# The second feed-forward's norm, fronts, logits and routing for two batches, placed in the attention's last periods

**Profiler page.** One profiled execution on the slowest core, in us unless ns is written; L12 is line 12 of the kernel. 1 busy time (PEld: TensorE's weight loads), 2 busy tenths in 40 slices (PEclk: granted clock), 3 DMA queues, 4 the chain that ended last, 5 costly groups with the idle time before them and its releaser, 6 DMA issues.

```text
span 1349.2 us, 21617 instructions
## 1 busy us (share of the span) xinstructions
PE 1273.4 (94%) x7858; PEld 796.0 (59%) x7858; DVE 823.9 (61%) x1352; ACT 614.0 (46%) x917; POOL 883.1 (65%) x652
## 2 busy tenths in 40 slices
PE   5999997699999999999999999999999983999998
PEld 3666664456666565656565656566666542666665
DVE  6656646776666666666666766666666522665632
ACT  3443432345455545455545455554545431433422
POOL 0533445578888887888788887888788830343343
PEclk9999999799999999999999999999999995999999
DMA  5343031123232332232332323232323210332140
GB/s 159 126 173 127 15 112 31 32 44 70 52 70 55 66 60 61 64 57 59 62 72 50 72 49 72 49 72 49 72 53 68 57 19 14 126 134 73 69 149 16
DMA packets 118680, 95.39 MB, mean 71 GB/s; under 512 B 75760, under 2 KB 85008, under 8 KB 118320
## 3 DMA queue, kind: packets, MB, share of 16 engines
q1 hardware_dynamic: 118576, 94.01, 28.0%
HBM read 57.53 MB, written 2.88 MB: 45 GB/s over the span
## 4 chain that ended last, share of the span: by engine, by line
PE 86%; DVE 6%; issue 3%; ACT 2%; DMA 2%; POOL 1%; SPq 0%; DVEq 0%; ACTq 0%; POOLq 0%
PE banks L965 17%; PE banks L431 13%; PE banks L948 13%; PE banks L442 9%; PE banks L980 7%; PE banks L924 6%; PE banks L889 6%; PE banks L953 4%; PE banks L989 4%; PE banks L908 3%; PE banks L931 1%; DVE neg_max L1110 1%; PE banks L393 1%; PE banks L386 1%; DMA rec_d<-rec_c 1%
## 5 line engine op out<-in xcount | busy, mean ns | idle before, releaser
L1110 DVE TENSOR_REDUCE neg_max<-banks 128x2 f32<-128x1024 f32 x256 | 313.3, 1224 | 105.6 <-PE banks L924 99.7
L1046 ACT ACTIVATE work<-banks 128x1024 f32<-128x1024 f32 x256 | 250.4, 1025 | 171.2 <-PE banks L953 171.2
L1194 POOL TENSOR_TENSOR turn<-turn,side_turned 128x512 f32<-128x512 f32 x128 | 160.7, 1277 | 131.8 <-DMA side_turned<-side 131.8
L965 PE MATMUL banks<-work 128*64 128x512 f32 x1024 | 234.6, 600 | 0.0
L544 ACT ACTIVATE o_t<-banks 128x512 f32<-128x512 f32 x160 | 95.4, 596 | 196.0 <-PE banks L431 193.2
L1188 POOL TENSOR_TENSOR turn<-turn,fenc 128x512 f32<-128x512 f32 x128 | 161.8, 1287 | 16.0 <-DVE side L1103 12.3
L1199 POOL TENSOR_TENSOR qk_l<-turn,qk_h 128x512 fp32r<-128x512 f32 x128 | 162.0, 1288 | 2.3 <-ACT qk_h L1051 2.3
L1204 POOL TENSOR_TENSOR work<-work 128x1024 f32<-128x1024 f32 x64 | 152.8, 2388 | 6.7 <-PE banks L965 6.7
L965 PEld LDWEIGHTS banks<-work 128*64 128x64 f32 x1024 | 68.0, 137 | 133.7 <-issue 111.3
L734 POOL TENSOR_TENSOR turn<-turn,work 128x512 f32<-128x512 f32 x56 | 72.3, 1293 | 99.4 <-DVE turn L670 99.4
L924 PE MATMUL banks<-qk_h 64*128 64x512 f32 x512 | 117.7, 454 | 11.3 <-DVE neg_max L1110 8.3
(11 more groups left out here) (162 smaller groups left out, 2301.2 us busy)
## 6 DMA issues: line engine op xcount, KB each, us to landing
work<-share SPq DMA_DIRECT2D x32, 1024.0 KB, 9.2
side_turned<-side SPq DMA_DIRECT2D x256, 128.0 KB, 3.1
rec_all<-rec_d SPq DMA_DIRECT2D x128, 128.0 KB, 3.1
x_tok<-in_x SPq DMA_DIRECT2D x8, 256.0 KB, 6.3
out<-x_tok SPq DMA_DIRECT2D x8, 256.0 KB, 9.2
work<-in_w_gate_up SPq DMA_DIRECT2D x1, 1280.0 KB, 7.3
work<-in_w_qk SPq DMA_DIRECT2D x1, 1024.0 KB, 7.8
den_d<-den_rows SPq DMA_DIRECT2D x64, 4.0 KB
```

The lines of the kernel that those rows point to most:

```text
L965: ins = nc.tensor.matmul(O[OWN[h], :], v_all[:, kt, n * DH:(n + 1) * DH], pt[:, g % 2, kt, h * T:(h + 1) * T], start=(kt == 0), stop=(kt = ...
L1046: nc.scalar.activation(pt[:, g % 2, kt, :], S[kt].rearrange("p h q -> p (h q)"), ACT.Exp, scale=QSCALE).then_inc(s["probs"], 1)
L1110: nc.vector.tensor_reduce(neg_max[:, g % 2, qt::DH], M2, AX.X, ALU.max, negate=True).then_inc(s["maxes"], 1)
L1194: nc.gpsimd.tensor_tensor(turn[:, g % 2, part], turn[:, g % 2, part], side_turned[:, part], ALU.add).then_inc(done, 1)
```

**Timings so far.**

| what | before |
|---|---|
| median of three runs | 1348.82 us |
| the profiled execution's own time | 1350.99 us |
| span of the profiled execution | 1349.2 us |
| TensorE (PE) busy | 1273.4 us, 94% |
| VectorE, ScalarE, GpSimd busy | 823.9, 614.0, 883.1 us |
| TensorE in the chain that ended last | 86% |
| PE busy, 1095 to 1105 us | 9.26 of 10 us, granted clock 1.00 |
| PE busy, 1105 to 1115 us | 4.01 of 10 us, granted clock 0.92 |
| PE busy, 1115 to 1125 us | 2.07 of 10 us, granted clock 0.50 |
| PE busy, 1125 to 1135 us | 2.08 of 10 us, granted clock 0.50 |
| PE busy, 1135 to 1150 us | 10.92 of 15 us, granted clock 0.59 |
| PE busy, 1150 to 1175 us | 22.86 of 25 us, granted clock 1.00 |

**Computes.**

```python
x = x + 0.5 * ffn(layernorm(x))
x = x + attn(layernorm(x))          # 16 heads of 64, rotary and Fourier terms on q and k
x = x + 0.5 * ffn(layernorm(x))

# ffn, for every token:
scores = softmax(x @ gate_w.T)                       # 8 experts
topk_w, topk_idx = top_k(scores, 2)                  # normalised, cut by a capacity per expert
comb = zeros(N, 8).at[token, topk_idx].add(topk_w * keep)
y  = sum over e of comb[:, e] * ((silu(x @ we_gate[e].T) * (x @ we_up[e].T)) @ we_down[e].T)
sh = (silu(x @ ws_gate.T) * (x @ ws_up.T)) @ ws_down.T      # 2 shared groups
```

**Patch.** For the second feed-forward, the norm of the first two batches goes into the attention's periods 54 to 57, the tokens into period 61, the fronts into 62, logits and most of the routing into 63. The attention's three trailing periods go: the out projections, reciprocals and residuals of the last three pairs stand behind units 0, 1, 5, 6 and 9 of the feed-forward. On SyncE the store of the first shares stands behind the denominators of the last pair, and the last pair's reciprocals behind the share loads of the first batch. Some tiles and banks change place, and the second two batches' steps come two units later. The core of the diff:

```diff
-FIRST_POSITIONS_AT, FIRST_SHARES_AT = 3, 4
+JOIN_NORM_AT = {54: range(0, 4), 55: range(4, 8), 56: range(8, 12), 57: range(12, 16)}
+JOIN_TOKENS_AT, JOIN_FRONTS_AT, JOIN_LOGITS_AT = 61, 62, 63
...
+            y_f, log_t = rec_all[:, 0, :], side[:, 0] if last else rec_all[:, 1, :]
+            act_g = turn[:, 0] if last else o_t
+            hid_first, hid_later = (joined_first, joined_later) if last else (alone_first, alone_later)
+            first_shift = 4 if last else 2
+            first_positions, first_shares = (0, 1) if last else (3, 4)
+            first_route = {0: range(22, 24)} if last else FIRST_ROUTE_AT
...
-            def after_attention(eng):
-                if last:
-                    eng.wait_ge(att["y_done"], att["ys"])
...
                     if i == first_of(b):
                         at_least(pe, s["y_copied"], b - 1)
+                        if b == 1:
+                            pe.wait_ge(s["rows_ready"], 1)
...
+                    if last:
+                        att["tensor"](pe, i)
+
+                if ahead == "fronts":
+                    for b in range(CB):
+                        front(b)
+                elif ahead == "logits":
+                    logits_t(0)
+                elif ahead == "turn":
+                    turn_logits(0)
+                if ahead:
+                    return
                 if not last:
...
+                if ahead == "tokens":
+                    tokens(0)
+                elif ahead == "high":
+                    for b in range(CB):
+                        x_high(b)
+                elif ahead == "logits":
+                    copy_logits(0)
+                elif ahead == "exps":
+                    exponentials(0)
+                if ahead:
+                    return
...
+                def norm_first(stages):
+                    for n in stages:
+                        if n == 0:
+                            routed.mark(nc.vector.memset(count[:], 0.0))
+                            routed.mark(nc.vector.memset(count_b[:], 0.0))
+                        norm(n, 0)
+
+                steps.eng = routed.eng = dve
+                if ahead in JOIN_NORM_AT:
+                    norm_first(JOIN_NORM_AT[ahead])
+                elif ahead == "tokens":
+                    first_tokens()
+                elif ahead == "low":
+                    for b in range(CB):
+                        x_low(b)
+                elif ahead == "route":
+                    for n in range(22):
+                        route(n, 0)
+                if ahead:
+                    return
...
-                after_attention(sp)
                 for c in range(CHUNKS):
                     share_out(c)
+                    if last and c == 0:
+                        sp.wait_ge(att["den_ps"], att["ys"])
                     for b in range(CB * c, CB * (c + 1)):
                         share_in(b)
+                        if last and b == 0:
+                            att["sync"](sp, True)
                         if last and b >= 3:
                             store(b - 3)
...
+                    if p == JOIN_LOGITS_AT:
+                        ffn2["tensor"](pe, "logits")
                     if exists(last):
                         for kt in range(TT):
                             apply_v(last, kt)
+                    if p == JOIN_LOGITS_AT:
+                        ffn2["tensor"](pe, "turn")
                     if exists(nxt):
                         turn_maxima(nxt, p)
+                    if p == JOIN_FRONTS_AT:
+                        ffn2["tensor"](pe, "fronts")
...
+                if tail is None:
+                    pe.wait_ge(ffn1["x_done"], B)
+                    for p in PERIODS:
+                        period(p)
+                    for kt in range(TT):
+                        apply_v(N - 1, kt)
+                elif tail == 0:
+                    project_out(N - 3, N)
+                    denominators(N - 1, N)
+                elif tail == 5:
+                    project_out(N - 2, N)
+                elif tail == 9:
+                    project_out(N - 1, N)
...
+                    if p == JOIN_TOKENS_AT:
+                        ffn2["scalar"](act, "tokens")
+                    if p == JOIN_FRONTS_AT:
+                        ffn2["scalar"](act, "high")
+                    if p == JOIN_LOGITS_AT:
+                        ffn2["scalar"](act, "logits")
...
+                    if p == JOIN_LOGITS_AT:
+                        ffn2["scalar"](act, "exps")
+
+                if tail is None:
+                    for p in PERIODS:
+                        period(p)
+                    copy_o(N - 1)
+                elif tail == 0:
+                    copy_den(N - 1)
...
+                    if p in JOIN_NORM_AT:
+                        ffn2["vector"](dve, p)
+                    if p == JOIN_TOKENS_AT:
+                        ffn2["vector"](dve, "tokens")
+                    if p == JOIN_FRONTS_AT:
+                        ffn2["vector"](dve, "low")
...
+                    if p == JOIN_LOGITS_AT:
+                        ffn2["vector"](dve, "route")
...
+                if tail is None:
+                    dve.wait_ge(ffn1["x_done"], B)
+                    for p in PERIODS:
+                        period(p)
+                elif tail == 1:
+                    reciprocals(N - 2)
+                    residual(N - 3)
+                elif tail == 5:
+                    reciprocals(N - 1)
+                elif tail == 6:
+                    residual(N - 2)
+                elif tail == 9:
+                    residual(N - 1)
...
                 pool.wait_ge(ffn1["x_done"], B)
                 for p in PERIODS:
                     period(p)
-
-            def sync(sp):
+                normalise(N - 3)
+                first_sum(N - 1)
+                normalise(N - 2)
+                normalise(N - 1)
...
+                if tail:
+                    reciprocals_out(N - 1)
+                    reciprocals_in(N - 1)
+                    return
...
                         turn_partitions(p + 3)
                     if exists(p - 1):
                         den_in(p - 1)
+                reciprocals_out(N - 2)
+                reciprocals_in(N - 2)
+                den_in(N - 1)
```

More of the change, by code:

```diff
@@ L46 @@
 REST_AT = 1
-FIRST_SHIFT = 2
 TOKENS_AT, FRONT_AT = (4, 5), (6, 7)
@@ L151, in macaron @@
         side_turned = sb("side_turned", [P, QK, T])
-        act_g = o_t[:, 0:2, :]
         route_room = side_turned[:].rearrange("p q t -> p (q t)")
@@ L168, in macaron @@
         fourier_s, fproj_s = turn[0:NF, 0, 0, :], turn[0:NF, 0, 1, 0:P]
-        hid_later = [turn[:, 1, 0], turn[:, 1, 1], o_raw[:, 0], o_raw[:, 1]]
-        hid_first = [work[:, n * T:(n + 1) * T] for n in range(6)] + hid_later
+        alone_later = [turn[:, 1, 0], turn[:, 1, 1], o_raw[:, 0], o_raw[:, 1]]
+        alone_first = [work[:, n * T:(n + 1) * T] for n in range(6)] + alone_later
+        joined_later = [o_raw[:, 0], o_raw[:, 1], turn[:, 1, 0], turn[:, 1, 1]]
+        joined_first = [work[:, n * T:(n + 1) * T] for n in range(8)] + joined_later[2:]
         xn2 = [xn, sb("xn_odd", [P, TT, D])]
@@ L321, in ffn, with logits_bank, small_bank, logits_ps @@
             XT, LP = bank[6], bank[7]
[L322 to L325, removed]
+            y_f, log_t = rec_all[:, 0, :], side[:, 0] if last else rec_all[:, 1, :]
[4 more added lines that the diff above has]
+            first_route = {0: range(22, 24)} if last else FIRST_ROUTE_AT
             step_sem, route_sem = dve_step[tag], sem(f"{tag}_route_step")
+            steps, routed = Steps(None, step_sem), Steps(None, route_sem)
             N = len(UNITS)
+            def logits_bank(c):
+                return bank[4] if last and c == 0 else XT
+            def small_bank(c):
+                return bank[5] if last and c == 0 else LP
+            def logits_ps(c):
+                return small_bank(c)[:, 0:2 * CT * E].rearrange("p (t b a e) -> p b t a e", b=CB, a=2, e=E)
+            def pos_ps(c):
+                return small_bank(c)[:, 0:CT * E]
+            def rows_ps(c):
+                return small_bank(c)[0:CT * E, 2 * CT * E:2 * CT * E + P]
             def at_least(eng, sem_, n):
@@ L334, in chunk @@
                 c = i // WINDOW + 1
-                return c, i % WINDOW - (FIRST_SHIFT if c == 1 else 0)
+                return c, i % WINDOW - (first_shift if c == 1 else 0)
             def experts(i):
@@ L355, in front_ps @@
             def front_ps(b):
-                return bank[5] if b == 1 else XT
+                return bank[5] if b == 1 else bank[4] if last and b == 0 else XT
             def in_sets(b):
@@ L369, in batch_at, with pe @@
                 return CB * c + at.index(q) if c < CHUNKS and q in at else None
-            def after_attention(eng):
-                if last:
-                    eng.wait_ge(att["y_done"], att["ys"])
-            def pe(pe):
+            def pe(pe, ahead=None):
```

(103 more changed lines are left out.)

**Estimate beforehand.** Nothing saturates; a serial hand-over between attention and second feed-forward sets the time. First unit 34 us earlier, 29 after some 5 come back, less 4 for a second chain and 1 for added steps: 24 us gained, 1324.5 us, range 1317 to 1334.

**Effect.** About level: a run takes 0.34% more time than it did.

The changed kernel takes 1351.31 us (median of 11 runs, 1348.95 to 1357.71) against 1347.2 us for the kernel before, measured beside it. The ratio is 1.0034, 95% interval 1.0018 to 1.0051: 4 us slower, where a gain of 24 us was forecast.

A forecast was written before the change was run, and what follows sets the result against it.

The forecast's parts named there:

- the steps added to the attention's periods: Norm, fronts and logits put under attention periods: the added steps there were to cost about 1 us.
- near 1109.5: Start of the second feed-forward's first unit: 3 us of TensorE work and hand-overs left ahead, so 34 us earlier.
- a serial chain through SyncE, GpSimd and VectorE: Behind the first unit: late shares store and pair 63's normalising make TensorE wait; about 4 us lost.
- 26 to 28: GpSimd's first weighting, in us behind the first unit; 21.2 us before the change.
- The range's upper end: 1334 us: share loads slowing the last reciprocals, leaving a gain of perhaps 15 us.
- The hole of 37.0 us: TensorE mostly waiting from 1106.44 to 1143.47, between last apply_v and first gate matmul; about 3 us to be left.
- the out projections and denominators between the units: The last ones, moved between feed-forward units, come back as some 5 us, cutting the 34 us to 29 us.
- before the eleventh unit: In the second feed-forward: TensorE waits for the first weighting before its tenth or eleventh unit, about 4 us lost.
- The strongest way to no gain: In-order queues put two round trips (20 us) and shares (9.6 us) end to end: near 1349 us; slower 0.03.
- the range's lower end of 1317: Fastest whole-kernel time in the range, in us, explained by a gain of 28 without TensorE's wait for the first weighting.
- the gain of 28: Whole kernel: gain in us if TensorE did not wait before its tenth or eleventh unit.

**Why the prediction was wrong.**

**The main cause.** The layer norm's small steps on VectorE were put where GpSimd runs its long instructions. There a step on 8 numbers a partition waited up to 2.4 us for a GpSimd instruction to end, and with it the attention's rotary products and TensorE. The four attention periods with the norm took 15.2 us longer. With the same steps moved to where GpSimd pauses they cost 3.4 us, and the kernel took 1342.07 us, 0.9946 of the kernel before; with GpSimd's sum of two key tiles taken out of those periods instead they cost 5.9 us, and it took 1343.78 us, 0.9967. So by these two runs 9 to 12 of the 15.2 us go with the wait for GpSimd, and taking most of it away is enough to turn the slower kernel into a faster one. The Trainium skill states the mechanism, in "SBUF — State Buffer", section "Who interferes with whom": VectorE and GpSimd share a pair of SBUF ports as an exclusive lock; a VectorE instruction with two inputs in SBUF contends for it with a GpSimd instruction that reads SBUF, one in a two-port mode with GpSimd in any case, and whoever issues first keeps it while the other blocks. The trace agrees: each stretched step of the norm ends 0.02 to 0.03 us after a GpSimd instruction.

**The step that failed.** The forecast put the steps added to the attention's periods at about 1 us; they cost 19.2 us: 15.2 in the norm's four periods, 2.1 in the period with the tokens (14.1 us after, 12.0 before), 1.9 in the rest. It gave no reason for the 1 us. In the old place the norm took some 5 us in a row, about 0.17 us a step, with GpSimd idle; 1 us supposes that it keeps this length and fits into VectorE's gaps. The trace of before did show otherwise: in the attention's own norm a step on 28 numbers a partition took 1.28 us and ended at 257.93, where GpSimd's pair of instructions ended at 257.88.

```profile
255.33 2.55 POOL L1199 TENSOR_TENSOR qk_l<-turn,qk_h 128x512 fp32r<-128x512 f32 x2 [0.96 <-ACT qk_h L1051]
...
256.65 1.28 DVE L273 TENSOR_TENSOR nt<-mv 128x28 f32<-128x28 f32 x1
```

With these 19.2 us the first unit of the feed-forward began at 1122.84 instead of near 1109.5, and not 34 but 20.6 us earlier than before.

**The second miss, a size.** The forecast said that a serial chain through SyncE, GpSimd and VectorE, from the last pairs' denominators to GpSimd's first weighting of a unit by its shares, would take part of the gain back. That was right, but its price of 4 us was too small: behind the first unit TensorE waited 1.88 us for the routing and 2.06 and 10.81 us for the last two pairs' normalised outputs, and the first weighting came 36.5 us after the first unit, not 26 to 28. Two things made the chain longer. The store of the last pair's reciprocals stood behind 2 MB of share loads, and its dependent load followed 10.95 us later; with the store issued ahead of them alone it followed after 4.5 us and the kernel took 1344.7 us, 0.9966 of the kernel before. The range's upper end had counted this, at a gain of 15 instead of 24. And VectorE took the reciprocals of the last pair but one only at 1131.50, behind the routing and the second unit, 10 us after the load of its denominators was issued at 1121.42.

The 1.88 us for the routing look like the main cause once more: two routing steps on 64 numbers a partition took 0.85 and 2.07 us where the same kind takes 0.23, and both ended 0.08 us after a GpSimd instruction. These 2.5 us are more than the whole wait; no run moved them.

```profile
1121.29 2.37 POOL L1310 TENSOR_TENSOR work<-work 128x1024 f32<-128x1024 f32 x1
...
1121.67 2.07 DVE L675 TENSOR_TENSOR side_turned<-side_turned,small 128x64 f32<-128x64 f32 x1
```

**What was right.** The hole of 37.0 us between the attention and the first unit did go, and the out projections and denominators between the units cost about the 5 us named. The longest wait did stand before the eleventh unit, as forecast. The strongest way to no gain, queues taken in order with units waiting behind them until the time stays near 1349 us, held in part: waits of 14.75 us behind the first unit. That the time came out near its 1349 us is partly chance, since the larger loss, 19.2 us, lay in the attention itself, which it didn't name.

**Two slips in the sums.** The kernel before less 24 us is 1324.8 us, not 1324.5, and the range's lower end of 1317 goes beyond the gain of 28 given as its reason. Neither bears on the outcome.

**What stays open.** Without GpSimd's sum in the norm's periods and with the reciprocals of the last two pairs moved up, the kernel took 1337.53 us, 0.9915 of the kernel before; TensorE still waited 4.99 us there for the last pair. That the rest up to the forecast gain of 24 us could be had was not shown. That the tokens' 2.1 us are the same collision is only argued: four of their instructions took 3.94 us together, 1.12 us before the change, while GpSimd worked. In the two runs without the sum that period even took 15.99 and 16.21 us, and why is open.

**What to carry to other kernels.**

Cost a moved instruction by what runs beside it in its new place, not by its duration in the old one: idle time on one engine is not free where a neighbour holds what both need. In a profile, look for short instructions with long durations, and for a second engine's instruction that ends with them; an engine whose busy time grows with the same number of instructions is a sign. A small transfer on a serial chain belongs ahead of bulk transfers in the same queue.

**What the runs showed of the hardware.**

- A small step waits as long as a larger one: one on 128x8 numbers took 2.41 us beside a GpSimd instruction of 2.38, one on 128x64 took 2.07 us beside one of 2.37 that had begun 0.38 us earlier. Not every VectorE instruction waits: statistics with one SBUF input took the usual 0.2 us each beside GpSimd (8 in 1.7 us), and maxima read from PSUM the usual 1.22 us. But steps with a single tensor input that go through tensor_scalar were stretched too, on floats (2.41 us) and on integers (2.29 us).
- The profile counts this wait as busy time: VectorE's grew by 17.6 us with the same instructions, and nothing of it stands among the waits.
- A 4 KB store issued behind 2 MB of loads took 10.95 us until its dependent load was issued; issued ahead of them it took 4.5 us. The Trainium skill says in "DMA: Bandwidth & Descriptors", section "Two DMAs through the same engine are not ordered", that descriptors of one queue start in order on an engine; the two durations agree with that.
